# The weighing of the last block's odd output steps: from four ScalarE instructions to one VectorE instruction

## The chip, the cores and the metric

The kernel runs on one core of a Trainium2 chip. The time is device microseconds (us) of one execution. The core's engines are named as in the profile: PE (TensorE, matmuls), DVE (VectorE), ACT (ScalarE), POOL (GpSimd) and SP (SyncE, which issues most DMAs). Each runs its own instructions strictly in program order and waits on semaphores that the others raise.

## The reference, cut to what matters

The input is 32 sequences of 128 tokens with 128 features. A first layer is an attention with modulated projections, followed by a mixture of experts whose attention has 16 expert projections each for queries, keys, values and output. The result is added to x. A second layer norms x in several ways, mixes them through a small network, routes each token to 2 of 8 experts and adds their outputs. The part at issue is the end of the first layer:

```
w = jax.nn.softmax(masked, axis=-1)              # n tokens x 16 experts
...
z = jnp.einsum('ne,nh->enh', w, o)
out = jnp.einsum('enh,ehc->nc', z, o_proj)       # sum over 16 experts of w * (o @ o_proj[e])
...
x = x + first_layer                              # then: norms, router, 8 experts on sorted tokens
```

## The kernel before, in words

The 4096 tokens are 8 blocks of 512 (`NBLK`, block 0 to 7), each of 4 tiles of 128 tokens. Every engine walks through one loop over a step counter `g`, and a table of offsets written by hand says which piece of work of which block stands in which step. The order on each engine is therefore fixed in the program.

**Output steps.** A block's output projection has 16 steps k = 0 to 15 (`project_out`, offset `PROJ_OUT`): tile j = k // 4, and a group of 4 experts. Three matmuls of 512 columns fill one PSUM bank with the products of 128 tokens with 4 experts' matrices. ACT then weighs them (`weigh_out`): four instructions, one for each expert, copy 128 columns times the token's weight (`w_out`, one scalar for each partition) into `terms`. `terms[0]` and `terms[1]` hold 128 columns x 9 floats each: 8 experts' terms side by side and one more slot (the old x, or the half sum). So the 128 floats that one instruction writes lie 36 bytes apart. After every second step DVE adds up 8 or 9 terms (`add_out`: "half" into the last slot of `terms[1]`, L1214, then "whole" into x, L1217).

In block 7 the even steps use PSUM bank 4 and the odd ones bank 2, except the last, which uses bank 4 again. A step's matmul waits until the bank's contents two steps before have been weighed (k = 15: one step before).

Block 7's steps stand at g = 137 to 152. In the same steps of g the second layer is already at work on blocks 3 to 6 (`COND_AT`): norms on DVE (`norm`, stats and `rstd`), table products on DVE (L1378, `gT` and `fT`), normalised copies on ACT, transposes and small matmuls on PE, router and choice (`choose`, `place`, `map_tiles`, `choice_weights`), and on POOL the sorting of rows to DRAM (`sort`). From g = 150 on the experts' tiles of the first four blocks follow (`tile_turned`, `tile_gate`, `tile_down` on PE; `xt`, `sg`, `hT`, `res` on ACT; `hp` on DVE), whose rows SP loads from the sorted DRAM buffer (`xs`). The second 39 tiles follow from g = 189.

`tile_gate` of the second tile uses bank 2 and waits for block 7's step 13; `tile_down` of the first tile uses bank 4 and waits for step 15.

Of the kernel before, what the change touches and what calls it, by code (L numbers as in the profile page):

```python
# [10 lines left out]
ALU = mybir.AluOpType  # L11
# [3 lines left out]
P = 128  # L15
NBATCH = 32
NTOK = NBATCH * P
TILES = 4
BLK = TILES * P
NBLK = NTOK // BLK  # L20
# [89 lines left out]
def tiles_of(ap):  # L110
    return ap.rearrange("p (t f) -> p t f", t=TILES)
# [11 lines left out]
        "a0", "b0", "p0", "y0", "a1", "b1", "y1", "shift"]  # L123

OUT_STEPS = [step for j in range(TILES) for step in (f"half{j}", f"whole{j}")]
TERM_STEPS = [step for j in range(TILES) for step in [f"x{j}"] + [f"e{E0 * j + n}" for n in range(E0)]]


# [25 lines left out]
def build(nc, ins, out, ctx):  # L154
# [3 lines left out]
    def signal(name, *steps):  # L158
        return Signal(semaphore(name), *steps)
# [248 lines left out]
    attn_dve = signal("attn_dve", "max", "scale", "inv", "w_out", "lo")  # L408
    out_pe = signal("out_pe", *numbered(("g", 16)))
    out_act = signal("out_act", *TERM_STEPS)  # L410
    out_dve = signal("out_dve", *OUT_STEPS)

    cond_pe = signal("cond_pe", "first", "second", "turned", "base", "bias")
# [60 lines left out]
    def out_bank(b, k):  # L474
        if b == NBLK - 1:
            return bank[2 if last_pairs(k) and k % 2 else 4]
        return bank[4] if b >= SECOND_BANK else bank[4 + k % 2]

    def last_pairs(k):

# [83 lines left out]
    def _(e):  # L564
# [121 lines left out]
        def project_out(b, k):  # L686
            j, four = k // 4, k % 4
            es = slice(4 * four, 4 * four + 4)
            ob = out_bank(b, k)
            await_weights(w)  # L690
            w.wait_ge(*attn_dve.at(b, "lo"))
            if b == NBLK - 1 and k == 1:
                w.wait_ge(*attn_act.at(b, "q2"))
            else:
                one = b == SECOND_BANK and k > 0 or b == SECOND_BANK + 1 or b == NBLK - 1 and (k == 0 or not last_pairs(k))
                n = 16 * b + k - (1 if one else 2)
                if n >= 0:
                    w.wait_ge(*out_act.at(n // 16, f"e{4 * (n % 16) + 3}"))
            hi, lo = oh[b % 2][:, col(j)], ol[b % 2][:, col(j)]
            e.matmul(ob, hi, wo[0][:, es, :], start=True, stop=False)  # L700
            e.matmul(ob, hi, wo[1][:, es, :], start=False, stop=False)  # L701
            e.matmul(ob, lo, wo[0][:, es, :], start=False, stop=True).then_inc(*out_pe.up(b, f"g{k}"))  # L702
# [169 lines left out]
        def tile_gate(t):  # L872
            w.wait_ge(ff_loaded, 16 * E1)
            if t % MTILES == 0:
                load_expert(t)
            w.wait_ge(*xs_copied.at(t, "t"))
            if t > 1:
                w.wait_ge(*hidden.at(t - 2, "t"))
            elif t == 1:
                w.wait_ge(*out_act.at(NBLK - 1, "e55"))  # L880
            e.matmul(bank[1 + t % 2], xt[t % 2], w_ff[:, expert_of[t], 0:2 * HID], start=True, stop=True).then_inc(  # L881
                *gated.up(t, "t"))
            if (t + 1) % MTILES:
                load_expert(t + 1)
# [9 lines left out]
        def tile_down(t):  # L894
            w.wait_ge(*h_copied.at(t, "t"))
            if t > 0:
                w.wait_ge(*weighed.at(t - 1, "t"))
            else:
                w.wait_ge(*out_act.at(NBLK - 1, "e63"))
            for i in range(2):  # L900
                ins_ = e.matmul(bank[4][:, 0:P], hT[t % 2][:, col(i)], w_ff[:, expert_of[t], col(4 + i)], start=i == 0,
                                stop=i == 1)
            ins_.then_inc(*downed.up(t, "t"))
# [58 lines left out]
    def _(e):  # L962
# [237 lines left out]
        def values_lo(b):  # L1200
            w.wait_ge(*attn_act.at(b, "hi"))
            if b > 1:
                w.wait_ge(*out_pe.at(b - 2, "g15"))
            e.tensor_tensor(ol[b % 2], bank[6], oh[b % 2].bitcast(F32), ALU.subtract).then_inc(
                *attn_dve.up(b, "lo"))

        def add_out(b, i):

            j, half = i // 2, i % 2
            w.wait_ge(*out_act.at(b, f"e{8 * i + 7}"))  # L1210
            if half == 0:
                if j > 0 or b > 0:
                    w.wait_ge(*(out_dve.at(b, f"whole{j - 1}") if j else out_dve.at(b - 1, "whole3")))
                e.tensor_reduce(terms[1][:, :, E0 // 2], terms[0], AX, ALU.add).then_inc(*out_dve.up(b, f"half{j}"))  # L1214
            else:
                w.wait_ge(*out_dve.at(b, f"half{j}"))
                e.tensor_reduce(x1[:, TILES * b + j, :], terms[1], AX, ALU.add).then_inc(*out_dve.up(b, f"whole{j}"))  # L1217
# [316 lines left out]
        for g in range(FIRST, END):  # L1534
            route = chain(stage_at(g, UNIT, inverse_norms), stage_at(g, BEST, best_logits), stage_at(g, MASK, active),
                          stage_at(g, WEIGH, weigh))
            if 0 <= g + 3 < NZ0:
                scale_input(g + 3)
            if g < 0:
                finish(route)  # L1540
            step(route, 3)
            due(g, SCORES, attention_top)
            due(g, W_OUT, attention_weights)
            due(g, V_SPLIT, values_lo)
            step(route, 3)
            b, k = block_at(g, PROJ_OUT + 1, 16)
            if b >= 0 and k % 2:
                add_out(b, k // 2)
            step(route, 3)
            due(g, TOP, top_due)  # L1550
            if g == EARLY + 1:
                top_early()
            step(route, 3)
            b, k = vals_at(g, 0)
            if b >= 0:
                for n in (2 * k, 2 * k + 1):
                    if av_on_dve(b, n):
                        av_product(b, n)
                    add_shifts(b, n)
                    step(route, 2)  # L1560
            if g == VALS_FIRST + 4:
                total(0)
            b, _ = block_at(g, TOTAL)
            if b > 0:
                total(b)
            for j in range(TILES):
                due(g, SUM[j], lambda b: score_sum(b, j))
                due(g, PROD[j], lambda b: product(b, j))
            finish(route)
            if g == MLP + 2:  # L1570
                cond_norm()
            if g == MLP + 3:
                cond_sum()
            if g == MLP + 5:
                cond_base()
            if g == MLP + 7:
                cond_bias()
            if g == TABLES:
                cond_tables()
            norm_3, norm_2, norm_1 = cond_due(g, STATS3, norm_out), cond_due(g, STATS2, norm_pn), cond_due(  # L1580
                g, STATS1, norm_x)
            choice, placing = cond_due(g, CHOOSE, choose), cond_due(g, PLACE, place)
            weave(tile_due(g, 0, tile_dest), (norm_3, 2), (norm_1, 2), (choice, 2))
            weave(tile_due(g, 1, hide), (norm_3, 5), (norm_1, 5), (norm_2, 5), (choice, 6), (placing, 2))
            finish(norm_3, norm_2, norm_1, choice, cond_due(g, PLACE + 1, choice_weights), placing)
            finish(cond_due(g, F1, one_hot), cond_due(g, PN, pathway), cond_due(g, TAB, lambda b: table_scaled(b, 2)),
                   cond_due(g, TAB + 1, lambda b: table_scaled(b, 1)),
                   cond_due(g, TAB0, lambda b: table_scaled(b, 0)))
            for group in range(2):
                if g == COND_AT[GROUP * group + GROUP - 1] + PLACE:  # L1590
                    finish(map_tiles(group))
            for i in range(GROUP):
                if g == TILES_AT[1] + ADD_A + 4 * i:
                    finish(add_result(i))
                if g == TILES_AT[1] + ADD_B:
                    finish(add_result(GROUP + i))

    @block.scalar
    def _(e):
# [173 lines left out]
        def weigh_out(b, k):  # L1773
            j, four = k // 4, k % 4
            ob = out_bank(b, k)
            w.wait_ge(*attn_dve.at(b, "w_out"))
            if b > 0 or k > 3:
                n = 8 * b + k // 2 - 2
                w.wait_ge(*out_dve.at(n // 8, ("half", "whole")[n % 2] + str(n % 8 // 2)))
            if four == 0:  # L1780
                w.wait_ge(loaded["x1"], 16)
                e.activation(terms[0][:, :, E0 // 2], x1[:, TILES * b + j, :], ACT.Copy).then_inc(
                    *out_act.up(b, f"x{j}"))
            w.wait_ge(*out_pe.at(b, f"g{k}"))
            for i in range(4):
                n = 4 * four + i
                e.activation(terms[four // 2][:, :, n % 8], ob[:, col(i)], ACT.Copy, bias=0.0,  # L1787
                             scale=w_out[b % 2][:, j, n:n + 1]).then_inc(*out_act.up(b, f"e{4 * k + i}"))


        def cond_weights():
# [117 lines left out]
        for g in range(FIRST, END):  # L1909
# [23 lines left out]
            due(g, MIRROR, mirror_due)  # L1933
            due(g, EXP, exponents)
            b, k = block_at(g, PROJ_OUT, 16)
            if b >= 0:
                weigh_out(b, k)
            if g == AW:
                cond_weights()
# [349 lines left out]
```

## Time and profile before

| | |
|---|---|
| median of 3 runs | 801.33 us (800.02 to 803.63) |
| the profiled execution's own time | 802.51 us, of it 800.3 us span |
| busy: PE, DVE, ACT, POOL | 666.1, 615.2, 548.4, 515.3 us (83, 77, 69, 64% of the span) |
| the chain that ended last, by engine | PE 32%, DVE 21%, POOL 20%, issue 11%, ACT 10% |
| weighing on ACT, all blocks (L1787) | 512 instructions, 164.6 us, 504 ns each |
| granted TensorE clock, mean | 0.974 |

The span is the stretch from the first to the last instruction on the chip; the own time lies 2.2 us above it. Busy shares are means over stages in which different engines are the last to be ready. Block 7's output steps lie between 572 and 626 us of the span, so the rows are taken there. In a timeline row the first number is the start, the second the duration, and the bracket at the end is the idle time of the engine before it and who ended it; consecutive rows of one engine overlap by up to 0.1 us.

### The profile page before, as it was taken

To read this page: it belongs to the slowest core of one execution; us is meant where nothing else is said; L and a number is where in the kernel's file an instruction comes from. 1 tells how busy PE (TensorE), PEld (TensorE's weight loads), DVE (VectorE), ACT (ScalarE), POOL (GpSimd) and SP (SyncE) were. 2 spreads that over 40 slices of the span, in tenths; PEclk is the share of its full clock that TensorE was granted. 3 is DMA by queue.
4 is the path that set the end of the run, shared out by engine and by line. 5 is a ranking of instruction groups with operands and counts; after the bars stand their busy time and mean duration, and the time that the engine had idled before them with its cause. 6 is when DMAs were issued, how large, how long until landed. Compare 5 with 4: busy or idle time off the path is not lost.

```text
span 800.3 us, 12551 instructions
## 1 busy us (share of the span) xinstructions
PE 666.1 (83%) x3155; PEld 494.4 (62%) x3155; DVE 615.2 (77%) x1759; ACT 548.4 (69%) x1559; POOL 515.3 (64%) x471
## 2 busy tenths in 40 slices
PE   2132887999999999999699999897787999889991
PEld 1020655867878778778587777774554566556661
DVE  2998978889999999999979877956797875523433
ACT  4353444677988788887567777758777866667771
POOL 3887799797895987969754333533412566776652
PEclk9999999999999999999899999998889999999996
DMA  7601676966758567656367855215112322226425
GB/s 223 220 1 54 142 174 147 168 168 144 168 123 174 144 132 165 143 140 158 84 151 176 172 141 123 83 37 198 40 50 70 97 64 71 75 81 203 121 77 174
DMA packets 93014, 101.55 MB, mean 127 GB/s; under 512 B 8720, under 2 KB 68272, under 8 KB 92816
## 3 DMA queue, kind: packets, MB, share of 16 engines
q1 hardware_dynamic: 86864, 87.18, 44.7%
q0 software_dynamic: 6080, 13.58, 5.4%
q8 instruction: 27, 0.44, 0.2%
q14 instruction: 43, 0.35, 0.2%
HBM read 66.82 MB, written 33.90 MB: 126 GB/s over the span
## 4 chain that ended last, share of the span: by engine, by line
PE 32%; DVE 21%; POOL 20%; issue 11%; ACT 10%; DMA 4%; SPq 1%; DVEq 0%; POOLq 0%; ACTq 0%
POOL av_l L1983 10%; POOL zl_l L1989 5%; PE bank L641 4%; PE bank L648 4%; PE bank L642 4%; POOL planes L2042 3%; ACT terms L1787 3%; PE bank L568 3%; PE bank L881 2%; DVE osum_l L1065 2%; DVE z_l L1178 2%; DVE sc_l L1024 2%; PE bank L700 2%; DMA xs_l<-sorted 1%; PE bank L702 1%
## 5 line engine op out<-in xcount | busy, mean ns | idle before, releaser
L1989 POOL TENSOR_TENSOR zl_l<-z_l,zh_l 128x512 fp32r<-128x512 f32 x128 | 165.0, 1293 | 100.8 <-ACT zh_l L1737 96.3
L1787 ACT ACTIVATE terms<-bank,w_out_l 128x128 f32<-128x128 f32 x512 | 164.6, 504 | 46.1 <-PE bank L702 44.2
L1983 POOL TENSOR_TENSOR av_l<-sc_l,kd_l 128x512 f32<-128x512 f32 x126 | 151.5, 1225 | 18.4 <-ACT sc_l L1679 11.1
L641 PE MATMUL bank<-zh_l,wqkvhi_l 128*128 128x512 f32 x384 | 156.8, 408 | 7.3 <-ACT zh_l L1737 5.8
L642 PE MATMUL bank<-zh_l,wqkvlo_l 128*128 128x512 f32 x384 | 153.8, 401 | 0.0
L648 PE MATMUL bank<-zl_l,wqkvhi_l 128*128 128x512 f32 x384 | 114.7, 407 | 10.9 <-POOL zl_l L1989 10.7
L2042 POOL DMA_INDIRECT planes<-res_l,dest_l x78 | 76.3, 978 | 61.9 <-issue 30.5
L1737 ACT ACTIVATE zh_l<-z_l 128x512 fp32r<-128x512 f32 x128 | 85.2, 665 | 34.6 <-DVE z_l L1178 24.6
L1178 DVE TENSOR_TENSOR z_l<-bank,w_all_l 128x512 f32<-128x512 f32 x128 | 86.9, 680 | 7.6 <-POOL zl_l L1989 5.1
L648 PEld LDWEIGHTS bank<-zl_l,wqkvhi_l 128*128 128x128 f32 x384 | 70.7, 190 | 33.7 <-POOL zl_l L1989 18.4
L641 PEld LDWEIGHTS bank<-zh_l,wqkvhi_l 128*128 128x128 f32 x384 | 73.9, 193 | 27.8 <-issue 10.6
L1065 DVE TENSOR_REDUCE osum_l<-av_l 128x32 f32<-128x512 f32 x128 | 82.5, 677 | 9.7 <-POOL av_l L1983 9.4
L642 PEld LDWEIGHTS bank<-zh_l,wqkvlo_l 128*128 128x128 f32 x384 | 73.9, 192 | 16.0 <-issue 0.7
L1520 DVE TENSOR_TENSOR hp_l<-sg_l,bank 128x256 f32<-128x256 f32 x78 | 32.7, 419 | 63.1 <-ACT sg_l L1892 62.0
L881 PE MATMUL bank<-w_ff_l,xt_l 128*128 x156 | 80.1, 595 | 0.7 <-issue 0.7
L700 PE MATMUL bank<-wohi_l,oh_l 128*128 128x512 f32 x128 | 63.2, 494 | 6.6 <-ACT terms L1787 6.4
L1217 DVE TENSOR_REDUCE x<-terms 128x128 f32<-128x1152 f32 x32 | 43.0, 1344 | 15.6 <-ACT terms L1787 15.6
L2029 POOL DMA_INDIRECT sorted<-yx,pos_l x32 | 31.5, 983 | 33.8 <-DVE yx L1429 24.0
L702 PE MATMUL bank<-wohi_l,ol_l 128*128 128x512 f32 x128 | 51.5, 402 | 0.0
L701 PE MATMUL bank<-wolo_l,oh_l 128*128 128x512 f32 x128 | 51.3, 401 | 0.0
L2029 POOL DMA_INDIRECT sorted<-yx_l,pos_l x32 | 31.3, 979 | 30.9 <-DVE yx_l L1429 22.1
L568 PEld LDWEIGHTS bank<-const,hp_l 128*128 128x128 f32 x156 | 21.4, 141 | 47.1 <-issue 23.7
(288 smaller groups left out, 1458.2 us busy)
## 6 DMA issues: line engine op xcount, KB each, us to landing
w_all_l<-w_rows SPq DMA_DIRECT2D x128, 256.0 KB, 3.8
sorted<-zero_row SPq DMA_DIRECT2D x30, 585.0 KB, 8.1
xs_l<-sorted SPq DMA_DIRECT2D x78, 65.0 KB, 2.0
pw_rows<-pw_row_l SPq DMA_DIRECT2D x32, 128.0 KB, 2.8
pw_l<-pw_rows SPq DMA_DIRECT2D x8, 512.0 KB, 4.1
parts_l<-planes SPq DMA_DIRECT2D x8, 512.0 KB, 4.4
w_ff_l<-in_w_ff SPq DMA_DIRECT2D x8, 384.0 KB, 7.2
xT_l<-in_xT SPq DMA_DIRECT2D x8, 256.0 KB, 4.1
```

The costliest lines, as they stand in the source:

```text
L641: e.matmul(bank[i], wqkv[0][:, k, i, :], zh[n % RING], start=k == 0, stop=False)
L642: e.matmul(bank[i], wqkv[1][:, k, i, :], zh[n % RING], start=False, stop=False)
L648: ins_ = e.matmul(bank[i], wqkv[0][:, k, i, :], zl[n % RING], start=False, stop=k == E0 - 1)
L700: e.matmul(ob, hi, wo[0][:, es, :], start=True, stop=False)
L881: e.matmul(bank[1 + t % 2], xt[t % 2], w_ff[:, expert_of[t], 0:2 * HID], start=True, stop=True).then_inc(*gated.up(t, "t"))
L1065: e.tensor_reduce(osum[:, j, HD * h0:HD * (h0 + QH)].rearrange("p (h d) -> p h d", d=HD), av[n % 4].rearrange("p (h d s) -> p h d s", s=HE ...
L1178: e.tensor_tensor(z[n % 3], bank[3], w_all[n % W_RING], ALU.mult).then_inc(*z_made.up(n, "z"))
L1737: e.activation(zh[n % RING], z[n % 3], ACT.Copy).then_inc(*z_rounded.up(n, "z"))
L1787: e.activation(terms[four // 2][:, :, n % 8], ob[:, col(i)], ACT.Copy, bias=0.0, scale=w_out[b % 2][:, j, n:n + 1]).then_inc(*out_act.up(b ...
L1983: e.tensor_tensor(dst, p, v, ALU.mult).then_inc(*av_made.up(av_count(b, n)[0], "av"))
L1989: e.tensor_tensor(zl[n % RING], z[n % 3], zh[n % RING].bitcast(F32), ALU.subtract).then_inc(*z_split.up(n, "z"))
L2042: e.indirect_dma_start(planes, bass.IndirectOffsetOnAxis(ap=dest[:, t:t + 1], axis=0), res[t % RES_RING], None).then_inc(res_written[t % R ...
```

## The change

In block 7 the odd steps k = 1, 3, ..., 15 are no longer weighed by ACT. DVE does each of these eight with one `tensor_tensor` over the whole bank (`weigh_step`): 512 products read from PSUM, times the four weights of the token broadcast along the columns, written to the same places in `terms`. It stands on DVE right ahead of the `add_out` that adds it up. ACT's eight times four instructions go. Two semaphores, `last_act` and `last_dve`, replace `out_act` for this block, and PE's waits follow.

```diff
@@ engine-wide helpers
+    last_act = signal("last_act", *LAST_STEPS)
+    last_dve = signal("last_dve", *[f"g{k}" for k in range(1, 16, 2)])
...
+    def whole_step(b, k):
+        return b == NBLK - 1 and k % 2 == 1
+    def term_made(b, name):
+        return last_act.at(0, name) if b == NBLK - 1 else out_act.at(b, name)
+    def step_weighed(b, k):
+        return last_dve.at(0, f"g{k}") if whole_step(b, k) else term_made(b, f"e{4 * k + 3}")
+    def step_factors(k):
+        j, four = k // 4, k % 4
+        return (terms[four // 2].rearrange("p c n -> p n c")[:, 4 * (four % 2):4 * (four % 2) + 4, :],
+                tiles_of(out_bank(NBLK - 1, k)), bc(w_out[(NBLK - 1) % 2][:, j, 4 * four:4 * four + 4], P))
@@ tensor (project_out; tile_gate of tile 1; tile_down of tile 0)
-                    w.wait_ge(*out_act.at(n // 16, f"e{4 * (n % 16) + 3}"))
+                    w.wait_ge(*step_weighed(n // 16, n % 16))
...
-                w.wait_ge(*out_act.at(NBLK - 1, "e55"))
+                w.wait_ge(*step_weighed(NBLK - 1, 13))
...
-                w.wait_ge(*out_act.at(NBLK - 1, "e63"))
+                w.wait_ge(*step_weighed(NBLK - 1, 15))
@@ vector
+        def weigh_step(k):
+            n = 8 * (NBLK - 1) + k // 2 - 2
+            w.wait_ge(*attn_dve.at(NBLK - 1, "w_out"))
+            w.wait_ge(*out_dve.at(n // 8, ("half", "whole")[n % 2] + str(n % 8 // 2)))
+            w.wait_ge(*out_pe.at(NBLK - 1, f"g{k}"))
+            out, made, weights = step_factors(k)
+            e.tensor_tensor(out, made, weights, ALU.mult).then_inc(*last_dve.up(0, f"g{k}"))
...
             b, k = block_at(g, PROJ_OUT + 1, 16)
+            if b >= 0 and whole_step(b, k):
+                weigh_step(k)
             if b >= 0 and k % 2:
                 add_out(b, k // 2)
@@ scalar
-            if b >= 0:
+            if b >= 0 and not whole_step(b, k):
                 weigh_out(b, k)
```

DVE around step 5, before. These are the last rows of `map_tiles` of block 3 (`tile_row`, `tile_expert`), the half sum (`terms`), and the two weights of block 3's rows (`yx`), for which POOL's sorting waits.

```order
L1499 TENSOR_TENSOR tile_ix_l_185<-tile_ix_l_185 1x39
L1503 TENSOR_SCALAR tile_row_l_186<-tile_ix_l_185 1x39
L1506 TENSOR_SCALAR tile_expert_l_188<-tile_ix_l_185 1x39
L1214 TENSOR_REDUCE terms<-terms 128x128
L1427 TENSOR_SCALAR yx_165<-r_l_169 128x4
L1429 TENSOR_SCALAR yx_165<-r_l_169 128x4
L1378 TENSOR_TENSOR fT_l_158<-fT_l_158,bank 128x512
```

The same place on DVE with the change.

```order
L1527 TENSOR_TENSOR tile_ix_l_185<-tile_ix_l_185 1x39
L1531 TENSOR_SCALAR tile_row_l_186<-tile_ix_l_185 1x39
L1534 TENSOR_SCALAR tile_expert_l_188<-tile_ix_l_185 1x39
L1232 TENSOR_TENSOR terms<-bank,w_out_l_126 128x4x128
L1242 TENSOR_REDUCE terms<-terms 128x128
L1455 TENSOR_SCALAR yx_165<-r_l_169 128x4
L1457 TENSOR_SCALAR yx_165<-r_l_169 128x4
L1406 TENSOR_TENSOR fT_l_158<-fT_l_158,bank 128x512
```

The weighing of step 5 (L1232) now stands ahead of the half sum and so ahead of `yx`; nothing else moved.

DVE around steps 11 and 13, before: the table products of block 5 (`gT`, `fT`), block 7's sums (`x`, `terms`) and the first tiles' destinations (`dest`).

```order
L1336 SCALAR_TENSOR_TENSOR rstd_l_154<-mean_var_l_152,rstd_l_154 128x4
L1378 TENSOR_TENSOR gT_l_161<-fT_l_159,bank 128x512
L1217 TENSOR_REDUCE x<-terms 128x128
L1378 TENSOR_TENSOR fT_l_159<-fT_l_159,bank 128x512
L1512 TENSOR_TENSOR dest_l_228<-xs_l_190,p_l_141 128x1
L1214 TENSOR_REDUCE terms<-terms 128x128
L1512 TENSOR_TENSOR dest_l_228<-xs_l_191,p_l_141 128x1
```

The same place on DVE with the change.

```order
L1364 SCALAR_TENSOR_TENSOR rstd_l_154<-mean_var_l_152,rstd_l_154 128x4
L1406 TENSOR_TENSOR gT_l_161<-fT_l_159,bank 128x512
L1232 TENSOR_TENSOR terms<-bank,w_out_l_126 128x4x128
L1245 TENSOR_REDUCE x<-terms 128x128
L1406 TENSOR_TENSOR fT_l_159<-fT_l_159,bank 128x512
L1540 TENSOR_TENSOR dest_l_228<-xs_l_190,p_l_141 128x1
L1232 TENSOR_TENSOR terms<-bank,w_out_l_126 128x4x128
L1242 TENSOR_REDUCE terms<-terms 128x128
L1540 TENSOR_TENSOR dest_l_228<-xs_l_191,p_l_141 128x1
```

Step 11's weighing went in ahead of `x` and so ahead of `fT`, step 13's behind the first `dest`.

PE's order does not move, only what it waits for. Here is the first tile's `tile_down` (L901) with its waits, before.

```order
L568 MATMUL bank<-const,hp_l_205 128x128 [waits h_copied,hidden]
L901 ISA [waits out_act]
L901 MATMUL bank<-w_ff_l_127,hT_l_206 128x128
L822 MATMUL bank<-bias_132,tri_l_174 128x512 [waits pick_dve]
L825 MATMUL bank<-p,s1T_l_142 128x128 [waits feat_act]
```

The same place on PE with the change.

```order
L587 MATMUL bank<-const,hp_l_205 128x128 [waits h_copied,hidden]
L920 ISA [waits last_dve]
L920 MATMUL bank<-w_ff_l_127,hT_l_206 128x128
L841 MATMUL bank<-bias_132,tri_l_174 128x512 [waits pick_dve]
L844 MATMUL bank<-p,s1T_l_142 128x128 [waits feat_act]
```

`tile_down` of the first tile now waits for DVE's weighing of step 15 instead of ACT's.

## Rows read from the trace of the kernel before

**Rows 1.** Busy time of each engine in one stretch, 577.60 to 611.60 us.
```profile
core 0: us, PE busy (x) PEld busy (x) DVE busy (x) ACT busy (x) POOL busy (x), PEclk, DMA share, GB/s
577.60:611.60 34.00, 26.36 (x108) 17.55 (x108) 31.16 (x126) 27.39 (x85) 8.96 (x10) 0.90 0.17 49
```

**Rows 2.** DVE's waits, 577.6 to 620 us: total, times, longest.
```profile
DVE rl_l L1392 <- PE bank L838: 3.3, 2, 2.9
DVE terms L1214 <- ACT terms L1787: 0.7, 1, 0.7
```

**Rows 3.** Timeline of DVE, 577 to 586 us: start, duration, instruction.
```profile
577.67 0.69 DVE L1352 TENSOR_TENSOR pn_l<-xn_l,pw_l 128x512 f32<-128x512 f32 x1 [1.94 <-ACT xn_l L1818]
578.39 0.69 DVE L1355 TENSOR_TENSOR pn_l<-pn_l,pw_l 128x512 f32<-128x512 f32 x1
...
584.04 1.35 DVE L1217 TENSOR_REDUCE x<-terms 128x128 f32<-128x1152 f32 x1
585.82 0.19 DVE L1392 COPY rl_l<-bank 128x32 f32<-128x32 f32 x1 [0.43 <-PE bank L838]
```

**Rows 4.** Timeline of DVE, 610 to 613 us.
```profile
610.92 0.68 DVE L1378 TENSOR_TENSOR fT_l<-fT_l,bank 128x512 f32<-128x512 f32 x1
...
612.33 1.35 DVE L1214 TENSOR_REDUCE terms<-terms 128x128 f32<-128x1152 f32 x1 [0.66 <-ACT terms L1787]
```

**Rows 5.** Timeline of PE, 611 to 614 us.
```profile
611.65 0.66 PE L568 MATMUL bank<-const,pn_l 128*128 128x128 f32 x4 [0.41 <-DVE fT_l L1378]
...
613.47 0.39 PE L702 MATMUL bank<-wohi_l,ol_l 128*128 128x512 f32 x1
613.97 0.33 PE L568 MATMUL bank<-const,xs_l 128*128 128x128 f32 x1
```

**Rows 6.** The chain that ended last, 535 to 640 us: start, duration, what.
```profile
by line: ACT terms L1787 12.0%; issue 10.1%; POOL sorted L2029 6.6%; PE bank L568 5.0%; PE bank L700 3.8%; PE bank L838 3.6%; DMA sorted<-yx,pos_l 3.2%; DMA xs_l<-sorted 3.1%; ACT xn_l L1818 2.8%; PE bank L701 2.8%; PE bank L702 2.8%; PE ba
...
582.77 0.99 ACT terms L1787 x3
...
610.69 3.24 DMA xs_l<-sorted
...
618.87 1.21 ACT terms L1787 x4
```

**Rows 7.** DVE's groups by line and shape: count, busy us, mean ns.
```profile
L1178 DVE TENSOR_TENSOR z_l<-bank,w_all_l 128x512 f32<-128x512 f32 x128 | 86.9, 680 | 7.6 <-POOL zl_l L1989 5.1 <-issue 1.6 <-ACT bank L1731 0.9
...
L1032 DVE TENSOR_TENSOR sc_l<-sc_l,bank 128x1024 f32<-128x1024 f32 x7 | 8.5, 1221 | 0.2
```

**Rows 8.** ACT's groups by line and shape.
```profile
L1787 ACT ACTIVATE terms<-bank,w_out_l 128x128 f32<-128x128 f32 x512 | 164.6, 504 | 46.1 <-PE bank L702 44.2
L1688 ACT ACTIVATE kT_l<-bank,style 128x128 f32<-128x128 f32 x32 | 9.1, 368 | 8.8 <-PE bank L568 8.8
L1658 ACT ACTIVATE sc_l<-dbl_l 128x448 f32<-128x448 f32 x7 | 7.3, 1039 | 0.2
...
L1658 ACT ACTIVATE sc_l<-dbl_l 128x224 f32<-128x224 f32 x2 | 1.2, 610 | 0.1
```

**Rows 9.** Timeline of PE, 622 to 626 us.
```profile
622.47 0.61 PE L901 MATMUL bank<-w_ff_l,hT_l 128*128 x4
...
624.14 1.02 PE L881 MATMUL bank<-w_ff_l,xt_l 128*128 x2
```

**Rows 10.** Timeline of DVE, 620 to 627 us.
```profile
620.54 0.42 DVE L1520 TENSOR_TENSOR hp_l<-sg_l,bank 128x256 f32<-128x256 f32 x1 [0.19 <-ACT sg_l L1892]
...
624.06 1.35 DVE L1217 TENSOR_REDUCE x<-terms 128x128 f32<-128x1152 f32 x1
...
626.35 0.40 DVE L1520 TENSOR_TENSOR hp_l<-sg_l,bank 128x256 f32<-128x256 f32 x1
```

**Rows 11.** Timeline of ACT at 625.9 us.
```profile
625.89 0.36 ACT L1892 ACTIVATE sg_l<-bank 128x256 f32<-128x256 f32 x1
```

**Rows 12.** PE's busy time in stretches of 2 us, granted clock, DMA.
```profile
575.00:577.00 2.00, 0.66 (x4) 1.00 0.22 71
...
579.00:581.00 2.00, 2.00 (x10) 0.50 0.32 93
```

More of the change, by code:

```diff
@@ L125 @@
 OUT_STEPS = [step for j in range(TILES) for step in (f"half{j}", f"whole{j}")]
+LAST_STEPS = [step for j in range(TILES) for step in
+              [f"x{j}"] + [f"e{E0 * j + n}" for n in range(E0) if n // 4 % 2 == 0]]
 TERM_STEPS = [step for j in range(TILES) for step in [f"x{j}"] + [f"e{E0 * j + n}" for n in range(E0)]]
@@ L1205, in values_lo @@
                 *attn_dve.up(b, "lo"))
+        def weigh_step(k):
[5 more added lines that the diff above has]
+            e.tensor_tensor(out, made, weights, ALU.mult).then_inc(*last_dve.up(0, f"g{k}"))
         def add_out(b, i):
             j, half = i // 2, i % 2
-            w.wait_ge(*out_act.at(b, f"e{8 * i + 7}"))
+            w.wait_ge(*step_weighed(b, 2 * i))
+            w.wait_ge(*step_weighed(b, 2 * i + 1))
             if half == 0:
@@ L1782, in weigh_out @@
                 e.activation(terms[0][:, :, E0 // 2], x1[:, TILES * b + j, :], ACT.Copy).then_inc(
-                    *out_act.up(b, f"x{j}"))
+                    *(last_act.up(0, f"x{j}") if b == NBLK - 1 else out_act.up(b, f"x{j}")))
             w.wait_ge(*out_pe.at(b, f"g{k}"))
@@ L1787, in weigh_out @@
                 e.activation(terms[four // 2][:, :, n % 8], ob[:, col(i)], ACT.Copy, bias=0.0,
-                             scale=w_out[b % 2][:, j, n:n + 1]).then_inc(*out_act.up(b, f"e{4 * k + i}"))
+                             scale=w_out[b % 2][:, j, n:n + 1]).then_inc(
+                                 *(last_act.up(0, f"e{4 * k + i}") if b == NBLK - 1 else out_act.up(b, f"e{4 * k + i}")))
         def cond_weights():
```

## Prediction

> **What bounds the kernel now.** I read four views of block 7's stretch, in this order. The window table says which engine has least room: from 577.6 to 611.6 us DVE is busy 31.2 of 34.0 us, ACT 27.4, PE 26.4 and POOL 9.0 [rows 1]. The rest of DVE's time is mostly the few hundredths of a microsecond between small instructions that wait for one another. So I looked at what DVE waits for: from 577.6 to 620 us it stood still only for the router (3.3 us in two pieces, the longer 2.9, the other 0.43 at 585.82), and 0.7 for ACT's weighing [rows 2, 3]. The chain of waits gives the other side: from 535 to 640 us ACT's weighing is its largest line, 12.0% [rows 6]. Of block 7's odd steps it holds two, step 3 with 0.99 us at 582.77 and step 15 with 1.21 us at 618.87. The timelines of DVE and PE show what comes behind. At 610.92 DVE makes the table product fT, PE waits 0.41 us for it and starts at 611.65, ends step 14's last matmul at 613.47 + 0.39 = 613.86, and turns the second expert tile at 613.97 [rows 4, 5]. That tile's rows had been under way from 610.69 to 613.93 [rows 6]. Two paths thus arrive at the expert tiles within 0.1 us of each other: choice of block 3, POOL's sorting, DMA; and DVE's dense work, PE. Both run through DVE.
>
> **The price of one weighing on DVE.** It reads 512 floats from PSUM and writes 512 floats 36 bytes apart. The trace of before has no such DVE instruction. From below: a DVE product of a bank with an SBUF operand, written without gaps, takes 0.68 us; 1024 columns take 1.221, so 0.139 us are fixed and 1.06 ns go to a column [rows 7]. From above: ACT shows what spread addresses cost. Its weighing into the same 36-byte steps takes 0.504 us, the same form written without gaps 0.368 [rows 8]: 0.136 us more for 128 columns, 1.06 ns each. Its mirror copy (L1658), which reads floats 24 bytes apart, takes 1.039 us for 448 and 0.610 for 224 [rows 8]: 0.429 us for 224, 1.92 ns each. If a spread access takes DVE the same 1.92 ns, the instruction takes 0.139 + 512 x 1.92 ns = 1.12 us. If it adds the same 1.06 ns, 0.68 + 0.54 = 1.22 us. I take 1.15, since spread addresses are what this instruction has in common with the ACT rows, and keep 0.68 and 1.22 as ends. The sum that follows needs the result, and DVE waits for its own end: 578.39 less 577.67 and 0.69 is 0.03 us [rows 3]. So d = 1.18 us a step, with ends 0.71 and 1.25.
>
> The contiguous DVE rows alone would say d = 0.71 here. The Trainium skill, "Advanced Engine Details and Errata", section "Memory Cachelines", speaks against that: SBUF has 16-byte lines, full speed needs at least two accesses to the same line, and an access to a new line each time pays a penalty; a step of 36 bytes hits a new line at every float. The ACT rows agree; no DVE row shows it. By the contiguous rows the sum below is 5.2 us, by the rule it is above that, without a figure.
>
> **Where the weighings land.** In DVE's order each stands right ahead of its sum.
> - Steps 1 and 3 stand ahead of the router's reading (rl) of block 3: 2 d = 2.36 us, less the 0.43 us that DVE idles there: 1.93. The router itself comes no later, since ACT's yx copies ahead of it no longer stand behind step 3's 0.99 us.
> - Step 5 stands ahead of yx, for which POOL's sorting waits: 3 d - 0.43 = 3.11 us for the path through POOL and DMA.
> - Steps 7, 9 and 11 stand ahead of fT at 610.92, with no idle time of DVE between: 6 d - 0.43 = 6.65 us for the path through PE. This path is now the later one by 3.5 us. The odd steps' matmuls also wait, through bank 2, for DVE's weighing of the odd step before. That hides behind the same lag: between the weighing of step 11 and the end of fT lie a sum of 1.35 us and fT's 0.68 [rows 3, 4], while step 13's three matmuls, which wait for that weighing, need three times 0.39 [rows 5].
> - Step 13 costs nothing: its sum had waited 0.66 us for ACT, and the 2.9 us of idle behind it cover the rest [rows 2, 4]. Without that cover it would be another 1.18.
> - Step 15's four ACT instructions leave the chain. Behind them DVE's hp at 620.54 had waited only 0.19 us for ACT [rows 10]; DVE's own work is nearly as late, so only 0.19 of the 1.21 comes back.
> - Step 15's own weighing stands ahead of the sum at 624.06, in a dense stretch on the chain: d = 1.18.
> - A new wait: tile_down of the first tile shares bank 4 with step 15. Before, it ran at 622.47; now it waits for that weighing, and second, h2, the next turn and gate are queued behind it on PE. Call T the start of the weighing (where the sum began at 624.06 before). From tile_down's start to the end of gate PE needs 624.14 + 1.02 - 622.47 = 2.69 us, then silu 0.36 [rows 9, 11], plus about 0.1 for the three handovers. So the hp that came at 626.35 can start at T + 1.15 + 2.69 + 0.36 + 0.1 = T + 4.30. DVE itself would be there at T + 1.18 + 626.35 - 624.06 = T + 3.47 [rows 10]. Extra: 0.83 us.
>
> The other ACT work ahead of DVE gets earlier or stays. ACT's even steps wait for sums that are now later, but what they feed are those sums and bank 4, both behind DVE's lag anyway.
>
> **Sum.** 6.65 - 0.19 + 1.18 + 0.83 = 8.5 us, in general 7 d + 0.2. Behind 626 us everything hangs on this chain: DVE, ACT and PE hand each other the same steps, so nothing gives it back. The profiled execution's own 802.51 us would become 811.0. That execution lay 1.2 us above the median of the three, so I put the sum on the median: 801.33 + 8.5 = 809.8 us. A run of this kernel tells 0.5%, 4.0 us, from no change.
>
> **Rivals.**
> - *Spread writes cost DVE nothing.* d = 0.71, 7 d + 0.2 = 5.2 us: 806.5. For it: all DVE rows at hand. Against it: ACT's two rows.
> - *Only the path through POOL and DMA counts.* If PE's queue has room that I don't see before the tiles, the delay is 3.11 - 0.19 = 2.9 us: 804.2, within 0.5%. Against it: PE stood ready only 0.1 us ahead of the DMA.
> - *Not slower: DVE takes the weighings in its idle time and the chain loses ACT's.* Steps 3 and 15 leave the chain: 0.99 + 1.21 = 2.2 us less, 799.1. For it: weighing is the chain's largest line. It decides as soon as DVE has idle time for six weighings, 7.1 us, before 611 us; the rows show 0.43 after the first.
> - *PE's clock falls once more.* In 575 to 577 PE was busy 0.66 of 2.00 us, and in 579 to 581 it ran at 0.50, its lower level of 1.2 GHz, while busy throughout [rows 12]. The new waits thin out PE's work. Between 611.65 and 618.87 PE is on the chain; if 2 us of its matmuls there run at the lower level, they take 4, which adds 2 us: 811.8.
>
> **Chances.** The forecast 0.48 (its own range 809 to 810.5), no cost of spreading 0.24, clock 0.08, POOL's path alone 0.08, not slower 0.12. Of the last I count 0.05 as faster by over 0.5%, if ACT's freed time brings more than the chain shows, and 0.07 as within it. Slower by over 0.5%: 0.48 + 0.24 + 0.08 = 0.80; within: 0.15; faster: 0.05. The range goes from POOL's path alone, 804, to the clock, 812, and leaves out the case that is not slower.
>
> **What would show it.** Right: eight DVE instructions of about 1.1 to 1.2 us in block 7; DVE without a gap from 577.7 to about 618; the second tile's turn near 620.6 instead of 613.97, preceded on PE by a wait for DVE's fT and not for the DMA; tile_down of the first tile waiting for DVE's weighing; from there all rows 8 to 9 us later. Wrong: weighings of 0.7 us; a gap of DVE of over 1 us before 611 us as it stands now; the tile's turn ending a wait for xs; or a stretch behind 626 us that gets shorter than before.

## The result and the profile after

The changed kernel takes 810.1 us (median of 10 runs, 807.12 to 811.55), the kernel before in the same runs 801.56 us (799.47 to 803.63). The ratio is 1.0101 with a 95% interval of 1.0084 to 1.0118: 8.5 us, 1.0%, slower. The profiled execution took 810.82 us with a span of 808.6 us, against 802.51 and 800.3 before. In both profiles block 7's stretch begins at the same moment, with DVE's pn at 577.67, so that times after it can be compared directly. All line numbers from here on are those of the kernel they belong to.

The window table of the changed kernel, over the same work as [rows 1], which now lasts to 618.70:

```profile
core 0: us, PE busy (x) PEld busy (x) DVE busy (x) ACT busy (x) POOL busy (x), PEclk, DMA share, GB/s
577.60:618.70 41.10, 30.15 (x108) 20.17 (x108) 37.67 (x133) 20.62 (x59) 9.21 (x10) 0.79 0.21 57
```

The stretch grew from 34.0 to 41.1 us, DVE's busy time by 6.5 us. ACT's fell by 6.8 us, and the kernel gained nothing from it (tiny, below). TensorE's mean granted clock fell from 0.90 to 0.79.

The group of the new instruction, and DVE's waits from 577.6 to 627 us (total, times, longest), against [rows 2]:

```profile
L1232 DVE TENSOR_TENSOR terms<-bank,w_out_l 128x512 f32<-128x512 f32 x8 | 8.6, 1072 | 0.0
```

```profile
DVE pn_l L1380 <- ACT xn_l L1849: 2.0, 1, 2.0
DVE rl_l L1420 <- PE bank L857: 1.6, 1, 1.6
DVE before_l L1469 <- PE bank L873: 0.7, 1, 0.7
```

No weighing ever waited ("0.0" at the end of its row). The first wait, for xn, is the one ahead of pn, where the stretch begins. Between it and 618 us this view lists one more, 0.7 us ahead of before_l. It stood in the kernel before too, with 0.24 us; the prediction had named only the waits for the router and for ACT's weighing. DVE's row of it, before and after:

```profile
588.63 0.19 DVE L1441 TENSOR_TENSOR before_l<-bank,filled_l 128x32 f32<-128x32 f32 x1 [0.24 <-PE bank L854]
```

```profile
590.96 0.19 DVE L1469 TENSOR_TENSOR before_l<-bank,filled_l 128x32 f32<-128x32 f32 x1 [0.73 <-PE bank L873]
```

The long wait for the router behind it fell from 2.9 to 1.6 us. DVE's timeline (start, duration, instruction), against [rows 3] and [rows 4]:

```profile
578.39 0.69 DVE L1383 TENSOR_TENSOR pn_l<-pn_l,pw_l 128x512 f32<-128x512 f32 x1
579.00 1.09 DVE L1232 TENSOR_TENSOR terms<-bank,w_out_l 128x512 f32<-128x512 f32 x1
580.18 1.36 DVE L1242 TENSOR_REDUCE terms<-terms 128x128 f32<-128x1152 f32 x1
...
585.23 1.08 DVE L1232 TENSOR_TENSOR terms<-bank,w_out_l 128x512 f32<-128x512 f32 x1
586.40 1.35 DVE L1245 TENSOR_REDUCE x<-terms 128x128 f32<-128x1152 f32 x1
587.67 0.18 DVE L1420 COPY rl_l<-bank 128x32 f32<-128x32 f32 x1
...
618.03 0.68 DVE L1406 TENSOR_TENSOR fT_l<-fT_l,bank 128x512 f32<-128x512 f32 x1
618.70 1.07 DVE L1232 TENSOR_TENSOR terms<-bank,w_out_l 128x512 f32<-128x512 f32 x1
619.86 1.35 DVE L1242 TENSOR_REDUCE terms<-terms 128x128 f32<-128x1152 f32 x1
```

Read from start to start, a weighing holds DVE for 1.18, 1.17 and 1.16 us in these three places. After two of them rl comes at 587.67 instead of 585.82 and without a wait, and after six fT comes at 618.03 instead of 610.92, 7.11 us late. What PE then does, against [rows 5]:

```profile
617.29 0.39 PE L721 MATMUL bank<-wohi_l,ol_l 128*128 128x512 f32 x1
617.52 0.27 PE L587 MATMUL bank<-const,xs_l 128*128 128x128 f32 x1
618.93 0.63 PE L587 MATMUL bank<-const,pn_l 128*128 128x128 f32 x4 [1.14 <-ACT pn_l L1855]
619.39 1.02 PE L810 MATMUL bank<-gT_l,p 128*128 128x512 f32 x2
...
620.72 0.39 PE L721 MATMUL bank<-wohi_l,ol_l 128*128 128x512 f32 x1
620.95 0.27 PE L587 MATMUL bank<-const,xs_l 128*128 128x128 f32 x1
621.06 1.02 PE L900 MATMUL bank<-w_ff_l,xt_l 128*128 x2
```

The row at 617.52 is the first tile's turn. The second tile's stands at 620.95 instead of 613.97, and no DMA is waited for. The first tile's gate follows it 0.11 us later. In the kernel before the turn stood right behind the end of its transfer, 613.93 [rows 6], and the gate came 1.07 us after the turn, as this row of its PE timeline shows:

```profile
615.04 1.12 PE L881 MATMUL bank<-w_ff_l,xt_l 128*128 x2 [0.74 <-issue]
```

The end of block 7, in DVE's timeline and then PE's, against [rows 9] and [rows 10]:

```profile
626.19 0.42 DVE L1548 TENSOR_TENSOR hp_l<-sg_l,bank 128x256 f32<-128x256 f32 x1
...
629.71 1.05 DVE L1232 TENSOR_TENSOR terms<-bank,w_out_l 128x512 f32<-128x512 f32 x1
630.85 1.35 DVE L1245 TENSOR_REDUCE x<-terms 128x128 f32<-128x1152 f32 x1
...
634.15 0.42 DVE L1548 TENSOR_TENSOR hp_l<-sg_l,bank 128x256 f32<-128x256 f32 x1 [0.89 <-ACT sg_l L1923]
```

```profile
630.90 0.71 PE L920 MATMUL bank<-w_ff_l,hT_l 128*128 x4 [2.35 <-DVE terms L1232]
```

hp at 620.54 became 626.19 (+5.65), the sum at 624.06 became 630.85 (+6.79), the hp at 626.35 became 634.15 (+7.80), now with a wait of 0.89 us behind tile_down, which itself waited 2.35 us for the weighing of step 15. At the end of the span 8.3 us are left.

### The profile page after: what moved, and what is told of

Same layout as the page of the kernel before. It is cut to its first block and busy times, and to the rows that moved or that the text cites. A ratio compares the mean times of both kernels' runs of the same rounds, so it can differ in the third digit from the quotient of the medians.

```text
span 808.6 us, 12529 instructions
## 1 busy us (share of the span) xinstructions
PE 671.1 (83%) x3155; PEld 498.2 (62%) x3155; DVE 624.0 (77%) x1767; ACT 540.2 (67%) x1527; POOL 515.7 (64%) x471
## 5 line engine op out<-in xcount | busy, mean ns | idle before, releaser
L1817 ACT ACTIVATE terms<-bank,w_out_l 128x128 f32<-128x128 f32 x480 | 154.4, 505 | 46.5 <-PE bank L721 44.7
L920 PE MATMUL bank<-w_ff_l,hT_l 128*128 x312 | 48.3, 278 | 3.0 <-DVE terms L1232 2.3
```

## The experiments

The moment at which the stretch begins differs by up to 4 us from one profiled execution to the next, also where the code ahead of it is the same. So each trace is read from its own pn (577.67 in the kernel before). The lag in this table is the start of an instruction less the start of pn, less the same in the kernel before:

| kernel | rl, 585.82 | yx, 594.40 | fT, 610.92 | hp, 620.54 | hp, 626.35 | gT, 635.62 |
|---|---|---|---|---|---|---|
| the change | 1.85 | 3.47 | 7.11 | 5.65 | 7.80 | 7.96 |
| dense | 1.05 | 2.29 | 4.68 | 3.08 | 6.17 | 6.17 |
| no15 | 1.86 | 3.48 | 7.13 | 5.93 | 5.97 | 5.98 |
| only13 | 0.03 | 0.08 | 0.08 | -0.96 | -0.93 | -0.92 |
| only15 | 0.03 | 0.05 | 0.06 | -0.89 | 1.28 | 1.36 |
| first3 | 1.86 | 3.48 | 3.49 | 3.81 | 3.83 | 3.84 |
| tiny | 0.02 | 0.29 | 1.12 | -0.20 | 1.06 | 1.22 |

Theory 1 is the prediction's: DVE is the bound in this stretch, each weighing puts its length into DVE's line, ACT's freed time is worth nothing there, and step 15 adds its own length and a stall behind tile_down.

**dense: without the spread addresses.** The products of the weighing go to contiguous addresses of a spare tile; the sums then lack the odd steps' terms.

```
-        return (terms[four // 2].rearrange("p c n -> p n c")[:, 4 * (four % 2):4 * (four % 2) + 4, :],
+        return (tiles_of(qT[0]),
```

> DVE's eight weighings write their 512 products without gaps into a spare buffer instead of 36 bytes apart into terms; the sums then read old values in the odd steps' places, so this part of the result is left out. Waits, order and instruction counts stay those of the changed kernel. Theory 1 (DVE's time in its own queue makes the difference, and spread writes make each weighing long): a weighing falls from 1.07 us to about 0.69, seven of them are on the path, so the time falls by 7 x 0.38 = 2.7 us, from 810.1 to about 807.4. Theory 2 (the new waits of PE for DVE and the lower clock that they bring make the difference, not the duration): the time stays at 810 us. Theory 3 (spread writes cost DVE nothing; 1.07 us comes from reading PSUM with a broadcast operand): the weighing stays at 1.07 us and the time at 810 us.

It took 807.67 us, ratio 1.008 (1.0054 to 1.0107). The group of the weighing:

```profile
L1232 DVE TENSOR_TENSOR qT_l<-bank,w_out_l 128x512 f32<-128x512 f32 x8 | 5.5, 682 | 0.0
```

682 ns instead of 1072: the spread addresses alone cost 0.39 us each, and the rival by which DVE writes them at no cost is out. Six of them are 2.34 us, and the lag at fT is 2.43 us less. At the end only 1.8 us are left of that, since PE fell to its lower clock behind tile_down: its gate there took 1.92 us, in the changed kernel 1.02 (at 632.68). Its row in dense:

```profile
628.80 1.92 PE L900 MATMUL bank<-w_ff_l,xt_l 128*128 x2
```

The Trainium skill, "Advanced Engine Details and Errata", section "Memory Cachelines", says that SBUF has 16-byte lines and that accesses to a different line each time pay a penalty. This pair of rows agrees, with 1072 against 682 ns for 512 floats.

**no15, only13, only15: one step at a time.** Only the set of steps differs; whole_step (shown) and the two signals follow it.

```
-        return b == NBLK - 1 and k % 2 == 1
+        return b == NBLK - 1 and k in WHOLE
```

WHOLE is (1, 3, 5, 7, 9, 11, 13), (13,) and (15,).

> The changed kernel with step 15 given back to ACT (four instructions), steps 1 to 13 on DVE. Theory 1: the weighing ahead of the sum (1.14 us) and the wait of tile_down for it (0.89 us of DVE idle at the next hp) go, ACT's 0.2 us of waiting at the hp before comes back: 1.8 us less, about 808.3 us. Theory 2 (PE's waits): PE no longer stands 2.35 us at tile_down, and the whole of it comes back: 807.7 us or less; the two lie too near for the time alone, so the trace decides: by theory 1 hp of the first tiles keeps its lag of 5.6 us, and no more than 0.2 is added behind it.

> The kernel before with step 13 alone weighed by DVE. Theory 1: it falls into DVE's 0.66 us wait for ACT and the 2.9 us of idle behind it: same as before, 801.6 us, within 1 us. Theory 2 (every handover of a weighing to DVE costs, wherever it stands): about an eighth of 8.5 us or more, 802.7 us.

> The kernel before with step 15 alone weighed by DVE. Theory 1: its weighing stands on the chain (1.14 us), tile_down's wait adds 0.8 to 0.9 us, ACT gives back 0.2: 1.8 us more, 803.4 us. Rival (ACT's four instructions were on the chain with 1.21 us, so taking them away pays): 800.4 us.

no15 took 809.1 us, ratio 1.0094 (1.0067 to 1.012); only13 801.99, 1.0013 (0.9992 to 1.0033); only15 804.43, 1.0038 (1.0014 to 1.0062). The table gives more than the times. Without step 15 the two hp keep one lag (5.93, 5.97), and gT, the last column, is 2.0 us earlier than in the whole change; the medians show 1.0 of it, within what they can tell. Step 15 alone adds 2.2 us between the two hp (-0.89 to 1.28): its length and the stall. Step 13 alone costs nothing at all. Neither gains from ACT's freed instructions: the rival by which the chain's loss of ACT's 1.21 us makes the kernel faster falls with only15, which lies 3 us above the kernel before. The -0.9 us that both show at hp is not the step's: it stands between fT and the gate (below).

**first3: three weighings ahead, none behind.** WHOLE is (1, 3, 5).

> Steps 1, 3 and 5 of the last block are weighed by VectorE, the other five odd steps by ScalarE as before. Theory 1 (VectorE is the bound between 578 and 612 us and each weighing puts 1.18 us into its line): 3 x 1.18 = 3.5 us of lag at the sum ahead of the second tile (3.3 to 3.8), of which about 1 us comes back at the first tile's gate, as in the runs with one step alone; 803.8 to 805.0 us. Rival (the loss comes from TensorE's matmuls at the lower clock after new waits, not from VectorE's count of instructions): the lag isn't 3.5 but near the whole change's 7.1 or below 2. Rival (ScalarE's freed time comes back): under 802.

805.03 us, ratio 1.0047 (1.0032 to 1.0061), at the upper end of what was expected. The lag at yx is 3.48 us, that of the whole change (3.47), and from there to fT nothing is added (3.49), where the whole change with three weighings more goes to 7.11. So the lag goes with the count of weighings, ahead of fT as far as it is looked at. Behind fT the lag is 4.74 us at the second tile's turn (616.16) and 3.88 at the gate: 0.86 us came back there as expected, but PE had fallen to its lower clock ahead of it and lost 1.25. These rows of its PE timeline show it; the first took 1.02 us in the changed kernel, at 619.39:

```profile
613.17 1.91 PE L811 MATMUL bank<-gT_l,p 128*128 128x512 f32 x2
614.09 1.41 PE L720 MATMUL bank<-wohi_l,oh_l 128*128 128x512 f32 x1
615.30 0.63 PE L721 MATMUL bank<-wolo_l,oh_l 128*128 128x512 f32 x1
```

**tiny: the same hand-over, next to no work.** All eight weighings stay in place, but each makes 8 of its 512 products; the rest of the odd steps' terms is left out.

```
-            e.tensor_tensor(out, made, weights, ALU.mult).then_inc(*last_dve.up(0, f"g{k}"))
+            e.tensor_tensor(out[:, :, 0:2], made[:, :, 0:2], weights[:, :, 0:2], ALU.mult).then_inc(
+                *last_dve.up(0, f"g{k}"))
```

> The eight weighings stay on VectorE, at the same places and behind the same waits, but each writes 8 of its 512 products (four rows of 2); the rest of the odd steps' terms is left out of the result, so this shows what taking ScalarE's 32 instructions away is worth when VectorE pays next to nothing. Theory 1 (VectorE's busy time is the cost, and ScalarE's freed time is worth nothing in this stretch): a pitch of 0.2 to 0.3 us for each, a lag of 1.4 to 2.1 us ahead of the second tile less about 1 us at the gate; 800.5 to 802.5 us. Rival (ScalarE's freed time, some 8 us, is worth something by itself and VectorE's weighing hides it): 793 to 798. Rival (the hand-over to VectorE, not its instruction, costs): the lag stays above 4 us and the time above 805.

802.54 us, ratio 1.0007 (0.9986 to 1.0028): the kernel before, within what can be measured. The lag at fT is 1.12 us. Its group:

```profile
L1232 DVE TENSOR_TENSOR terms<-bank,w_out_l 128x8 f32<-128x8 f32 x8 | 1.3, 162 | 0.0
```

This is the run that decides about ACT. ACT loses all 32 instructions as in the change, DVE pays 1.3 us in all, and nothing is gained. Taking ACT's work away in this block is worth nothing, and up to fT the price is the time that DVE's instruction takes: six short ones leave a lag of 1.12 us there, six long ones 7.11.

One new wait has a price of its own. Between the two hp the lag still grows, from -0.20 to 1.06 us: 0.25 of it up to the sum at 624.12, and 1.01 behind that sum, where PE waited for step 15's weighing at tile_down:

```profile
624.17 0.71 PE L920 MATMUL bank<-w_ff_l,hT_l 128*128 x4 [1.46 <-DVE terms L1232]
```

In the change the stall behind that sum is 1.01 us (6.79 to 7.80) too, with a weighing of 1.05 us instead of 0.16. So this 1.0 us comes from where step 15's weighing stands in DVE's order, not from its length. That tiny ends near the kernel before nevertheless is due to about 1 us that came back between fT (1.12) and the gate (0.16), as in the runs with one step.

**b6, b6one, b6and0, b6and7: the same instruction where DVE waits for ACT.** If the theory is right, a weighing belongs where DVE stands still for ACT's. In the kernel before that is in block 6; this row is from its DVE timeline:

```profile
557.05 1.35 DVE L1217 TENSOR_REDUCE x<-terms 128x128 f32<-128x1152 f32 x1 [4.67 <-ACT terms L1787]
```

In b6 the last block goes back to ACT, and DVE weighs steps 11 and 13 of block 6; b6one has step 11 only; b6and0 is b6 with step 0 of block 7, b6and7 is that with step 7 of block 6.

```
-        return b == NBLK - 1 and k % 2 == 1
+        return b == WB and k in WHOLE
```

WB is NBLK - 2, block 6, and WHOLE is (11, 13) in b6; the signals, the bank and the weights follow them.

> The last block is weighed by ScalarE as before; of the block ahead of it steps 11 and 13 are weighed by VectorE, where in the trace before VectorE waited 4.7 us for ScalarE's terms (557.05) and ScalarE was the one that TensorE waited for (0.5 us at 557.07, 0.24 at 558.47, 0.6 at 568.55). Theory 1 (a weighing costs VectorE's 1.1 us where VectorE is the bound, and gives ScalarE's 1.0 us back where ScalarE is): 0.8 to 2.0 us faster than before, 799.3 to 800.6 us. Rival (a weighing on VectorE costs wherever it stands): slower by 1 to 2.4 us. Rival (TensorE's lower clock at 560 to 565 takes the gain back): the same within 0.3 us.

> As the kernel with steps 11 and 13 of the block ahead of the last, with step 11 alone. Theory 1: ScalarE reaches yx 1.0 us sooner, so TensorE's L838 at 558.47 starts up to 1.0 us sooner; 0.4 to 1.0 us faster than before, 800.3 to 801.0 us. Rival (a weighing on VectorE costs wherever it stands): slower by 1.1 us. Rival (lower clock takes it back): the same.

> As the kernel with steps 11 and 13 of the block ahead of the last on VectorE (796.95 us), and step 0 of the last block as well, the one whose terms ScalarE writes just ahead of the layer norm's h and xn; the other steps of the last block stay on ScalarE. Theory 1 (a weighing costs where VectorE is the bound and gives back where TensorE and VectorE wait for ScalarE): VectorE waited 1.22 us for xn there and now does 1.15 us of weighing in that time, ScalarE's xn comes 1.0 us sooner; VectorE's pn starts 0.1 to 0.6 us sooner, 796.3 to 796.9 us. Rival (the weighing pushes VectorE's line from pn on): pn up to 1.1 us later, 797.2 to 798.0 us.

> As the kernel before it in this list, with step 7 of the block ahead of the last on VectorE too. In the trace before its sum followed VectorE's two pn without a wait (544.25), so by theory 1 VectorE is late by 1.15 us there; but TensorE waited 0.39 us for ScalarE's terms at 545.16, and the next sum of that block had 4.7 us to spare. Theory 1: within 0.5 us of the kernel before it, 796.2 to 797.4 us. Rival (ScalarE alone is the bound there): 1.0 us faster, 795.3 to 795.9. Rival (VectorE's lag is kept): 1.1 us slower, 797.5 to 798.0.

b6 took 796.95 us, ratio 0.9938 (0.9914 to 0.9963); b6one 799.8, 0.9966 (0.995 to 0.9981); b6and0 797.72, 0.9928 (0.9899 to 0.9957, against 802.5 beside it); b6and7 799.8, 0.996 (0.9941 to 0.998). So there is a version that beats both kernels: b6, or b6and0, which the intervals don't tell apart. b6 brought more than the 0.8 to 2.0 us that were expected, and b6one (799.8) lies 0.5 us below its range; what the clock would bring had no term in either. DVE's timeline in b6:

```profile
551.51 1.08 DVE L1234 TENSOR_TENSOR terms<-bank,w_out_l 128x512 f32<-128x512 f32 x1 [0.29 <-PE bank L723]
552.68 1.35 DVE L1247 TENSOR_REDUCE x<-terms 128x128 f32<-128x1152 f32 x1
```

From the half sum ahead (550.43 before, 549.28 in b6) to block 7's pn (577.67 and 571.91) it is 27.24 us before and 22.63 in b6, 4.61 less. The larger part is TensorE's clock. The same matmuls, from the router's L838 to the rank matmuls, in the kernel before and then in b6:

```profile
558.40:564.60 6.20, 6.13 (x20) 4.65 (x20) 2.74 (x21) 2.45 (x8) 0.00 (x0) 0.51 0.00 0
```

```profile
556.10:559.50 3.40, 3.31 (x20) 2.52 (x20) 2.08 (x18) 2.46 (x9) 0.00 (x0) 1.00 0.00 0
```

Twenty matmul rows take 6.13 us at a granted clock of 0.51 and 3.31 us at 1.00. Before, PE had waited for ACT's terms (0.50 us at 557.07) just ahead of the fall, which shows from 557.6 on (0.62 of full clock in 557.6 to 557.9, 0.50 behind), and for ACT's yx (0.24 at 558.47) behind it; in b6 neither wait is listed, and the clock stays up. That gives 2.8 of the 4.6 us. Of the other 1.8 PE's waits for ACT account for 1.5: 0.50 and 0.24, which are gone, 0.60 at 568.55, also gone, and 0.48 at 570.20, of which 0.29 is left. The other traces say the same. In all eight kernels in which ACT weighs the whole of block 6, the wait ahead of the router's matmuls is there (0.49 or 0.50 us), the clock falls, and the stretch up to pn takes 27.12 to 27.24 us; only first3 took 26.00. There, with the same code in block 6, the fall came later: the same twenty rows ran at 0.66 and took 4.95 us, in the other seven 6.1 to 6.2. In the four kernels in which DVE weighs step 11 the wait is gone, and the rows take 3.3 us at 1.00. So what the clock costs here is measured; that it was the missing waits that kept it up goes with all twelve traces, but was not tested apart from the move of step 11.

b6one has 23.25 us from its half sum (550.74) to pn, so step 13 is worth 0.6 us and step 11 4.0. In its profile 1.7 us had been lost ahead of step 11 in matmuls at the lower clock (0.55 in 545 to 550 us). In b6and0 the stretch is 22.26 us, 0.37 less than in b6, inside the expected 0.1 to 0.6. The medians don't show it: b6and0's 797.72 us lies in the range of the rival by which pn comes later, which is not what its trace shows. In b6and7 it is 22.24 us, but from pn to the half sum ahead it is 10.37 us, in b6and0 7.45. PE's timeline in b6and7 names the cause:

```profile
545.72 0.79 PE L721 MATMUL bank<-wohi_l,oh_l 128*128 128x512 f32 x1 [4.52 <-DVE terms L1234]
```

Step 7's weighing stands behind two pn on DVE, and PE needs its bank. PE waited 4.52 us for it, in b6and0 1.96 for ACT's, and then worked at 0.55 to 0.60 of full clock until 551. I had compared DVE's lag with the slack of the next sum and left out who else waits for the bank; the rival "lag is kept" came nearest, and the loss was larger than its 1.1 us.

## Why the prediction was right, and where it wasn't

The forecast was 809.8 us, the result 810.1, and the mechanism is in the main the one that the runs show: DVE had no room, and ACT's freed time is worth nothing there. Some terms missed, and the misses largely cancelled: 0.5 us too little up to fT, 0.2 for the stall of step 15 and 0.5 behind it, against 1.3 us too much between fT and hp. That the forecast came within 0.3 us is therefore partly luck.

- **The price of a weighing.** 1.15 us busy was forecast, 1.07 measured (1.047 to 1.116), below my spread ends of 1.12 to 1.22. DVE waits longer for its own end than I took: 1.18 - 1.09 is 0.09 us at 579.00, not 0.03. The pitch is thus 1.13 to 1.20 us against the forecast 1.18. dense shows that the spread costs 0.39 of it.
- **Lags on the way.** rl 1.93 forecast, 1.85 measured. yx 3.11 and 3.47, fT 6.65 and 7.11: both 0.4 to 0.5 us more. Behind that stands the wait ahead of before_l, which grew by 0.49 us: PE made the rank matmuls at its lower clock, in 1.00 us (at 589.92) instead of 0.62 (at 587.98). In the kernel before the clock was at 1.00 when they began and fell while they ran (0.66 in 588.3 to 588.6). With the change it had fallen ahead of them, behind a wait of PE for DVE's marks of 2.35 us instead of 1.03. The window table of PE alone shows it (busy, granted clock, DMA):

```profile
588.00:590.00 2.00, 0.31 (x2) 0.57 0.00 0
590.00:592.00 2.00, 2.00 (x10) 0.50 0.04 8
592.00:594.00 2.00, 2.00 (x4) 0.50 0.00 0
```

  The clock rival had the right mechanism, but at another place, and 0.5 us of it instead of 2.
- **What releases PE at the tiles.** I had said DVE's fT. In the trace PE waited 1.14 us for ACT's pn at 618.93, since ACT's step 12 stood ahead of it and waited for PE's matmuls, which again ran at the lower clock (0.50 from 610 to 614 us). Just ahead of them PE had stood waiting through bank 2 for DVE's weighing of step 9; the prediction had looked at step 13's matmuls alone and called such waits hidden. PE's row of that wait, and then ACT's two rows:

```profile
610.48 0.79 PE L719 MATMUL bank<-wohi_l,oh_l 128*128 128x512 f32 x1 [1.80 <-DVE terms L1232]
```

```profile
616.12 1.28 ACT L1817 ACTIVATE terms<-bank,w_out_l 128x128 f32<-128x128 f32 x4 [2.01 <-PE bank L721]
617.15 1.63 ACT L1855 ACTIVATE pn_l<-pn_l,rstd_l 128x128 f32<-128x128 f32 x4
```

  pn ended at 618.78 and fT itself at 618.71, so the two arrive 0.07 us apart and the size holds: 6.98 us at the second tile's turn. In dense PE waited for fT there (0.97 us), in no15 and tiny for pn.
- **A gain that I did not see: 1.0 us at the first tile's gate.** Lag 6.98 at the turn, 6.02 at the gate (615.04 to 621.06). Before, the turn came right behind its DMA, and 0.74 us of "issue" lay between it and the gate, where the code reads the tile's expert number into a register (load_expert). Where the turn came later than its DMA, the gate follows it after 0.11 us (the change, tiny), 0.21 (first3) or 0.28 (only13); only15 lies between with 0.66. So the reading seems to go on while earlier matmuls run; that is inferred from these gaps, and nothing was tried on the reading itself.
- **Step 13** was forecast at nothing and costs nothing (only13, no15). **Step 15** was forecast at 1.18 + 0.83 - 0.19 = 1.82 us; in the change 2.15 us lie between the hp at +5.65 and the one at +7.80, 1.14 of them the weighing and 1.01 the stall (0.83 forecast); no15 takes 2.0 away.
- **The sum.** 8.5 us forecast. The trace has 7.11 - 1.09 (fT to gate) - 0.37 (gate to hp) + 1.14 + 1.01 + 0.16 = 7.96 at block 6's gT, and 8.3 at the end of the span, of which 0.3 lie in the tail, whose length varies by about 1 us from run to run. The medians differ by 8.5.

The rivals: "spread writes cost nothing" is refuted by 1072 against 682 ns. "Only POOL's path" falls with first3 and the change, which agree at yx (3.48, 3.47) and differ by 3.6 us at fT; first3 and no15, both without step 15, then differ by 2.1 us at gT (3.84, 5.98). "Not slower" falls with only15 and tiny.

## What to carry to other kernels

Ask of the receiving engine, not of the one that is relieved: ACT lost 6.8 us of busy time in the stretch and the kernel got 8.5 us slower, and with DVE's price removed the relief was worth nothing. Two such instructions were worth 4.7 us in block 6, most of it the one (step 11) that went where the receiver stood idle waiting for just this work, and more than half of that lay in matmuls that now ran at the full clock. And when a step changes its engine, look up all who wait for it: the sum behind it, but also the bank that it frees for PE.

## What the runs showed of the hardware that I had not expected

- A short wait of PE can go with a loss through the clock that is larger than the wait: behind one of 0.50 us twenty matmul rows took 6.13 us at 0.51 of full clock, and 3.31 us at 1.00 where that wait was gone.
- A DVE product of 512 floats from PSUM to addresses 36 bytes apart takes 1.07 us, to contiguous ones 0.68; ACT's form had shown 1.06 ns for each spread float, DVE's shows (1072 - 682) / 512 = 0.76 ns.
- A small DVE product of four rows of 2 floats still takes 0.162 us.
